# Weighing the selection on ScalarE in the third layer's adding pass

## The diff under test

For the first 56 groups, VectorE no longer multiplies the selection by the weights. It writes the weights to `WE` instead of `WEP`, writes the plain selection and signals it. ScalarE multiplies the selection in place, with eight operations, one for each tile of 128 x 96, that take the tile's weight as their scale, and then signals TensorE. In ScalarE's program the weighing of groups 1 and 3 of a turn stands behind `refill`, that of group 2 behind the node work's `write_rows`, and that of group 0 behind `copy_sums`. For the other 48 groups VectorE multiplies as before; it waits once for ScalarE at the change-over.

```diff
@@ -2736,7 +2736,7 @@
             chain, pass_chain, zeroed, split = sem("y_chain"), sem("y_pass"), sem("y_zeroed"), sem("y_split")
             placed, row_out, terms, row_hot = sem("y_placed"), sem("y_rowout"), sem("y_terms"), sem("y_rowhot")
             row_in, win_in = [sem("y_row0"), sem("y_row1")], [sem("y_win0"), sem("y_win1")]
-            block_ready, settled = sem("y_block"), sem("y_settled")
+            block_ready, settled, sel_plain = sem("y_block"), sem("y_settled"), sem("y_selplain")
             ic_ready, gathered = sem("y_ic"), [sem(f"y_gathered{b}") for b in range(RING)]
             kept_rows = [sem(f"y_kept{b}") for b in range(RING)]
             landed = [sem(f"y_landed{b}") for b in range(RING)]
@@ -2901,18 +2901,31 @@
                             if group + RING < GROUPS:
                                 more_indices(act, group, group % RING, group // RING)
 
+                def weigh(act, turn, b):
+                    i, q = edge(turn, b), b % 2
+                    if i < PICKED:
+                        act.wait_ge(sel_plain, i + 1)
+                        for u in range(U):
+                            ins = a.activation(SEL[:, q, u, :], SEL[:, q, u, :], ACT.Copy, scale=WE[:, q, u, 0:1])
+                        ins.then_inc(sel_ready, 1)
+
                 def act_turns(act):
                     for turn in range(LAPS):
                         n, blk = chunk_of(turn)
                         if n >= 0:
                             act.wait_ge(acc_chain, edge(turn, 0) + 1)
                             copy_sums(act, S, n, blk, 2, False)
+                        weigh(act, turn, 0)
                         refill(act, turn, 1)
+                        weigh(act, turn, 1)
                         if n >= 0:
                             root(act, S, n + 1, 2)
                             write_rows(act, S, n, blk, 2, X, False)
+                        weigh(act, turn, 2)
+                        if n >= 0:
                             copy_turned(act, S, n, 2)
                         refill(act, turn, 3)
+                        weigh(act, turn, 3)
 
                 @block.scalar
                 def _(act):
@@ -3044,6 +3057,7 @@
                     picked = i < PICKED
                     ce = Chain(dve, edge_chain, i * 5 if picked else PICKED * 5 + (i - PICKED) * 2)
                     window_of(dve, regs[q], turn, b)
+                    weights = WE[:, q, :, 0] if picked else WEP[:, q]
                     if picked:
                         dve.wait_ge(own_ready, i + 1)
                         if i + 1 < PICKED:
@@ -3053,13 +3067,18 @@
                         ce.step(v.tensor_tensor(PICK, PS[7][:, 0:U * NB].rearrange("p (u n) -> p u n", u=U), PICK, ALU.mult))
                         dve.sem_inc(own_taken, 1)
                         ce.step(v.tensor_reduce(RSUM, PICK, AXX, ALU.add))
-                        ce.step(v.tensor_tensor(WEP[:, q], NUM[:, ds(k8, U)], RSUM, ALU.mult))
+                        ce.step(v.tensor_tensor(weights, NUM[:, ds(k8, U)], RSUM, ALU.mult))
                     else:
                         dve.wait_ge(landed[b], turn * 16 + 16)
-                        ce.step(v.tensor_tensor(WEP[:, q], NUM[:, ds(k8, U)], LANDED[b][:, :, D], ALU.mult))
+                        ce.step(v.tensor_tensor(weights, NUM[:, ds(k8, U)], LANDED[b][:, :, D], ALU.mult))
                     dve.wait_ge(pe_done, i + 3)
                     ce.step(select(q, k))
-                    v.tensor_tensor(SEL[:, q], SEL[:, q], per(WEP[:, q], W), ALU.mult).then_inc(sel_ready, 1)
+                    if picked:
+                        dve.sem_inc(sel_plain, 1)
+                    else:
+                        if i == PICKED:
+                            dve.wait_ge(sel_ready, PICKED)
+                        v.tensor_tensor(SEL[:, q], SEL[:, q], per(WEP[:, q], W), ALU.mult).then_inc(sel_ready, 1)
                     w = window(dve, regs[1 - q])
                     dve.wait_ge(pe_done, i + 4)
                     add_window(dve, w, 1 - q, acc_chain, i + 1)
```

## What the kernel has to compute

```python
def _L2_gnn_ref(x, edge_index, w_i, w_j):
    idx_j, idx_i = edge_index[0], edge_index[1]
    e = (x @ w_i)[idx_i] + (x @ w_j)[idx_j]
    e = jnp.where(e > 0, e, LEAKY_SLOPE * e)
    alpha = _segment_softmax(e.astype(jnp.float32), idx_j, n)   # exp(e) / sum over idx_j
    msgs = alpha[:, None] * x[idx_j]
    out = jax.ops.segment_sum(msgs, idx_i, num_segments=n)
    return jax.nn.relu(out)
```

## Baseline

| | before |
|---|---|
| time, median of 3 | 4092.51 us |
| profiled execution, its own time | 4086.03 us |
| its span | 4084.2 us |
| mean granted TensorE clock | 0.64 of full speed |
| PE busy | 2798.8 us (69%) |
| DVE busy | 2378.2 us (58%) |
| ACT busy | 1037.9 us (25%) |
| POOL busy | 2889.7 us (71%) |
| L3062 (the weighing on VectorE) | 104 times, 953 ns each, started 2423.6 to 2947.1 us |

### Profiler output for the unedited kernel

The page is one execution under the profiler, slowest core; times in us unless marked ns, Lnnn a source line. Parts: engine busy times, 40 slices in busy tenths (PEclk is TensorE's granted clock), DMA queues, the critical chain, the costliest instruction groups (busy, mean ns, idle before and its releaser), DMA issues. The chain is left out here.

```text
span 4084.2 us, 70030 instructions
## 1 busy us (share of the span) xinstructions
PE 2798.8 (69%) x19808; PEld 2489.7 (61%) x19808; DVE 2378.2 (58%) x6703; ACT 1037.9 (25%) x2899; POOL 2889.7 (71%) x2960
## 2 busy tenths in 40 slices
PE   2566676667637777619999977678846666666666
PEld 2444454445436666519999976667735566656555
DVE  5777777777743444437766768887633434444443
ACT  0244544445410111104444420111101111111111
POOL 2777777777747777735777777777457777777775
PEclk7566656565658888755555557777756656666666
DMA  4344444444425666435666678877622222222222
GB/s 121 96 113 130 117 131 116 130 116 133 128 67 144 147 146 157 86 84 166 180 184 180 179 198 264 259 245 251 221 67 79 80 81 79 81 80 80 80 80 60
DMA packets 344872, 545.17 MB, mean 133 GB/s; under 512 B 111194, under 2 KB 213422, under 8 KB 341374
## 3 DMA queue, kind: packets, MB, share of 16 engines
q1 hardware_dynamic: 236434, 337.24, 26.1%
q0 software_dynamic: 94176, 195.16, 20.6%
q10 hardware_dynamic: 14000, 9.82, 0.8%
HBM read 417.34 MB, written 129.11 MB: 134 GB/s over the span
## 5 line engine op out<-in xcount | busy, mean ns | idle before, releaser
L628 POOL DMA_INDIRECT G<-table,IC x2096 | 2024.2, 966 | 751.3 <-issue 635.2
L2936 POOL DMA_INDIRECT G<-table,IC x448 | 467.0, 1042 | 196.1 <-issue 139.3
L2936 POOL DMA_INDIRECT G<-table2c,IC x384 | 372.0, 969 | 119.9 <-issue 117.1
L1284 PE MATMUL PS<-SEL,GW 128*128 128x96 f32 x1664 | 370.6, 413 | 77.6 <-DVEq L1360 76.9
L3636 DVE TENSOR_TENSOR_SCAN GW<-BIG,GW,PS 128x512 f32<-128x512 bf16 x208 | 266.2, 1280 | 269.4 <-PE PS L3568 265.7
L1284 PEld LDWEIGHTS PS<-SEL,GW 128*128 128x128 f32 x1664 | 346.1, 317 | 117.5 <-DVEq L1360 116.3
L3588 PE MATMUL PS<-SEL,BIG 128*128 128x96 f32 x1664 | 319.8, 371 | 115.7 <-ACT BIG L3540 115.7
L3588 PEld LDWEIGHTS PS<-SEL,BIG 128*128 128x128 f32 x1664 | 297.8, 277 | 150.8 <-ACT BIG L3540 150.8
L3568 PE MATMUL PS<-IDENT,G 128*128 128x128 f32 x832 | 204.7, 427 | 269.2 <-DMA G<-table,IC 269.2
L2950 PE MATMUL PS<-BIG 128*128 128x49 f32 x1680 | 377.5, 412 | 1.1 <-ACT BIG L2885 1.1
L2950 PEld LDWEIGHTS PS<-BIG 128*128 128x128 f32 x1680 | 371.3, 333 | 1.3 <-ACT BIG L2885 1.3
(11 more groups left out here) (387 smaller groups left out, 5105.8 us busy)
## 6 DMA issues: line engine op xcount, KB each, us to landing
rows_ahead<-G SPq DMA_DIRECT2D x104, 520.0 KB
GW<-source_in_block SPq DMA_DIRECT2D x160, 256.0 KB
G<-table,IC POOLq DMA_INDIRECT x2544
SCRATCH<-rows_ahead SPq DMA_DIRECT2D x78, 520.0 KB
SCRATCH<-edge_places SPq DMA_DIRECT2D x209, 192.0 KB
edge_counts<-BIG SPq DMA_DIRECT2D x24, 1568.0 KB
BIG<-run_mask SPq DMA_DIRECT2D x104, 256.0 KB
PROD<-edge_counts SPq DMA_DIRECT2D x42, 448.0 KB
```

The source lines that it names most:

```text
L628: pool.indirect_dma_start(out=G[:, b, u, 0:width], out_offset=None, in_=table, in_offset=bass.IndirectOffsetOnAxis(ap=IC[:, b * U + u:b * ...
L1284: t.matmul(PS[q][:, 0:W], GW[:, q, u, :], SEL[:, q, u, :], start=u == 0, stop=u == U - 1)
L2936: pool.indirect_dma_start(out=GS[:, b, u, 0:width], out_offset=None, in_=table, in_offset=bass.IndirectOffsetOnAxis(ap=IC[:, b * U + u:b * ...
```

## Measured

| | before | after |
|---|---|---|
| time, median | 4090.38 us (8 runs) | 4121.74 us (8 runs) |
| lowest to highest | 4085.12 to 4092.7 us | 4118.94 to 4125.75 us |
| span of the profiled execution | 4084.2 us | 4124.8 us |

A forecast was written before the change was run, and what follows sets the result against it. GpSimd's gathers, about 20.5 us a pair, were taken to pin the adding pass's picked turns at 24.4 us. The sum was 4092.5 - 0 + 2.5 = 4095 us, 8 times in 10 between 4088 and 4108 us.

The forecast's parts named there:

- The freed VectorE time is worth nothing: Adding pass, picked part: 953 ns a group off VectorE, 53 us in all, becomes idle time, as gathers do not move.
- The cost of the ScalarE step, 2.2 to 3.5 us a group: Picked part: eight 96-wide ScalarE operations a group should cost 2.2 to 3.5 us, where one VectorE operation cost 0.95.
- A turn of 21.5 to 24 us, still under the gathers' 24.4: Picked part: the loop from selection over weighing and matmuls to the sum two groups on gives 21.5 to 24 us.
- The matmuls at 2.9 us: TensorE's matmuls between weighing and sum, taken as 2.9 us in the turn's loop and at the picked part's end.
- Weighing behind the index copies would cost 2 to 3 us, by waits for gathers: End of the picked part: weighing, matmuls and sum follow the last pair's release, to about 2747.5 us, 2 to 3 later.
- The 48 groups with unchanged code: Later part of the adding pass: these groups keep their code, and their gathers end where they did.
- The way to the other side: Picked part: ScalarE step of 3.5 us or more, gather waits delay weighing; turns 26 us, time 4110 us; slower: chance 0.28.

## Looking back

### Why the prediction was wrong

The kernel became 31 us slower (ratio 1.0079), where no change was forecast: 4095 us, between 4088 and 4108. The main cause is the place of one small operation in ScalarE's queue. The square root of the node work's layer norm (0.3 us) was written behind the weighing of the turn's second group. With only that square root moved ahead of the weighing, the kernel took 4094.7 us, a ratio of 1.0020, so the place alone cost about 0.59%, or 24 us (the kernel before measured 4085.89 us beside this run). The counter-test agrees: with VectorE weighing as before and ScalarE doing operations of the same size for nobody, the ratio was 1.0063, and with the square root ahead of them it was 1.0001.

Point by point:

- **The freed VectorE time is worth nothing: right.** The prediction said that the turns are pinned to GpSimd's gathers, and that 53 us off VectorE would become idle time. With the weighing left out altogether the kernel took 4085.74 us, a ratio of 0.9997. The kernel before shows the pinning in VectorE's waits for SyncE's loads, 17.9 us over the first 56 groups.
- **The cost of the ScalarE step, 2.2 to 3.5 us a group: right, at its lower end.** Eight operations took 2.23 us. "ScalarE: Activation LUTs" of the Trainium skill, in the section "What ACT_TABLE_LOAD costs", puts an ACTIVATE with one per-partition pointer operand at 186 + 93 ns plus 0.833 ns an element, with 93 ns of overlap back to back. An estimate by the page's figures is 359 ns for 96 elements and 2.22 us for eight operations; the trace agrees, with a median of 359 ns and 2.23 us.
- **A turn of 21.5 to 24 us, still under the gathers' 24.4: this step failed.** Turns took 27.06 us on average. The working, whose terms are not all given, followed only the way from selection over weighing and matmuls to the sum. It left out that VectorE needs the square root between a turn's second and third groups, and that the root came to run behind the weighing that stands ahead of it in ScalarE's program: in one turn the statistics were done at 2682.61 us, the root ran at 2688.87, right behind the weighing, and VectorE went on at 2689.19. VectorE waited 1.84 us a turn for it.
- **The matmuls at 2.9 us: this term was mis-sized, since it was an average of two clocks.** While VectorE was late, TensorE ran out of work for 1.56 us ahead of the third group in the turn looked at, and the granted clock stayed at 1.2 GHz over that group, where in the same place before it had risen to 2.4 GHz. The group took 3.73 us instead of 2.38 (3.73 us in 10 of 11 turns, before in 2), the relations, which are TensorE's next work, were late too, and VectorE waited 3.0 us a turn for them. With three useless matmuls in the hole, the third group took 2.0 to 2.1 us in 6 of 11 turns, the mean turn fell to 26.05 us and the ratio to 1.0051: about 11 of the 31 us came back through the clock, on four runs whose interval (1.0034 to 1.0068) just touches that of the change. As with the root's move both waits shrank at once, the two parts are not a sum but a chain, begun by the root.
- **Weighing behind the index copies would cost 2 to 3 us, by waits for gathers: wrong.** The index copies waited for no gather, because the pass had become slower than the gathers.
- **The 48 groups with unchanged code: right in their time**, 201.7 us before and 202.2 us after. That their gathers would end where they did was wrong: the last one began at 2961.2 us instead of 2922.0.
- **The way to the other side** was named with turns of 26 us and 4110 us, but for another reason, a ScalarE step of 3.5 us or more and ScalarE's waits for gathers. The turns were longer still, the step took 2.23 us, and the waits were not there.

What stays open: 0.20% is left when the root is moved (interval 0.10 to 0.31%). In the profiles of the changed kernel and of the one with the root moved, turns 0 to 2, which have no node work, took 58.9 and 59.6 us, where the kernel before took 53.9. With half of the weighing they took 54.5 us. The prediction had no term for them. With VectorE weighing and ScalarE doing idle operations they took 56.4 us, and 56.8 us with the root ahead, so some 2.5 to 3 us of the 5 are there even though TensorE does not wait for ScalarE. The rest fits the longer way from selection over ScalarE to the matmuls, but no run isolates it, and these are single profiles. How far each turn's clock depends on the hole wasn't settled either, as filling it mended only part.

### What to carry to other kernels

Before work is moved to an engine that looks idle, read its program in order and ask of each small operation behind the new one who waits for it: here a 0.3 us square root, held back by 2.2 us of weighing, cost more than all the rest of the handover. A turn that is pinned to another engine has slack for some such waits and not for all. With half of the weighing VectorE waited 3.2 us a turn for root and relations and the turn grew by 0.1 us; with all of it, it waited 4.8 us and the turn grew by 2.6 us. And a hole in TensorE's work can cost again nearly what it is long, because the granted clock rises later: behind one of 1.56 us a group took 3.73 us instead of 2.38. Taking the moved work out altogether is a cheap first test: here it showed that nothing was to be won.

### What the runs showed of the hardware

- Three matmuls whose result nobody reads, 1.21 us in the turn looked at, made the kernel about 11 us faster, against the changed kernel, by letting the granted clock rise earlier in part of the turns. In the turn looked at it was 1.00 of 2.4 GHz over the third group, which took 2.02 us.
- In the kernel after, VectorE's sum starts 0.38 us behind the end of the selection ahead of it (L676, 15.2 us by that releaser in 39 of 60 groups). In the kernel before, a multiplication stood between, which began 0.03 us behind the selection (2661.37 + 0.96 = 2662.33, then 2662.36), and the sum followed it without a gap. The signal of the plain selection and the register operation for the sum's place stand ahead of the sum in the program; that they ran under the multiplication before is a reading of the program, and no run isolates it. So taking 953 ns of VectorE's work away shortened its own program by less than that: by about 0.6 us where the gap shows.
